# Norms of w by transposes and row sums, zero states left out, and another order of the loop, in a gated slot attention kernel

### What does this kernel compute?

```python
q, k = short_conv(h @ Wq, cq), short_conv(h @ Wk, ck)      # 4 taps, then silu
v, w = short_conv(h @ Wv, cv), l2norm(short_conv(h @ Ww, cv))
g, beta = log_sigmoid(h @ Wf1 @ Wf2), sigmoid(h @ Wb)
def step(carry, xs):
    gt = exp(g_t); bw = b_t * w_t
    Sk = Sk * gt + outer(k_t, bw)
    Sv = Sv * gt + outer(bw, v_t)
    a = softmax((q_t @ Sk) * SCALE)
    return (Sk, Sv), a @ Sv
o = scan(step, zeros, (q, k, v, w, g, beta))               # zero states at each sequence's start
o = o * rsqrt(mean(o * o) + EPS) * norm_w * sigmoid(gate)
x = x + o @ Wo
x = x + quantized_linear(layernorm(x))
```

### What does the change do?

The sums of squares of w, per token, were made by a Square on ScalarE in w's own layout and four products with a column of ones on TensorE. Now TensorE transposes the four chunks of w into a bank (WT), and ScalarE squares each from there with a row sum (`accum_out`). The addition, the power and the product with beta, of which VectorE did the first and the last, are all on GpSimd. The state update at the end of a sequence, whose result was overwritten by zeros, and the product with the zero state at its start are left out. PSUM banks are assigned anew, the waits on them with it, and the steps of a slot have another order on every engine.

```diff
-        PJ = (L[0], O, Z[1], L[0])
-        SSA = (Z[0], O, X[0], Z[1])
+        PJ = (X[1], X[0], X[1], O)
+        SSA = (X[0], X[1], Z[0], Z[1])
...
+        WT = O
...
             def w_norms(n):
-                pe.wait_ge(wsq.handle, wsq.at(n, 1))
...
-                for c in range(C):
-                    t = mm(S[:, 256 + c:257 + c], lhsT=ysq[:, c * P:(c + 1) * P], rhs=ones[:], start=True, stop=True)
+                pe.wait_ge(silu.handle, silu.at(n, 1))
...
+                for c in range(C):
+                    t = tr(WT[:, c * P:(c + 1) * P], y[:, par(n), 3, c * P:(c + 1) * P], eye[:])
                 t.then_inc(wss.handle, 1)
...
             def states(n, c):
...
+                if c == C - 1 and n % UN == UN - 1:
+                    return
...
             def o_products(n, c):
...
-                mm(oc, lhsT=ST[:, par(n), c, P:2 * P], rhs=AE[:, c, INCL:INCL + P], start=True, stop=False)
-                t = mm(oc, lhsT=vc[:, par(n), c, :], rhs=Pn[:, c, :], start=False, stop=True)
+                state = c > 0 or n % UN > 0
+                if state:
+                    mm(oc, lhsT=ST[:, par(n), c, P:2 * P], rhs=AE[:, c, INCL:INCL + P], start=True, stop=False)
+                t = mm(oc, lhsT=vc[:, par(n), c, :], rhs=Pn[:, c, :], start=not state, stop=True)
...
             def w_square(n):
-                act.wait_ge(silu.handle, silu.at(n, 1))
-                act.wait_ge(wss.handle, wss.at(n - 1, 1))
-                fn(ysq[:], y[:, par(n), 3, :], ACT.Square).then_inc(wsq.handle, 1)
+                act.wait_ge(cnat.handle, cnat.at(n - 1, 1))
+                act.wait_ge(wss.handle, wss.at(n, 1))
+                for c in range(C):
+                    fn(ysq[:, c * P:(c + 1) * P], WT[:, c * P:(c + 1) * P], ACT.Square, accum_out=wq[:, c:c + 1]
+                       ).then_inc(wsq.handle, 1)
...
-            def w_norm(n):
-                dve.wait_ge(wss.handle, wss.at(n, 1))
-                TS(cvv[:], S[:, 256:260], 4.0 * L2EPS, None, ALU.add).then_inc(cv.handle, 1)
-
-            def w_factor(n):
...
-                TT(cn[:], cpw[:], beta[:, head(n), x:x + C], ALU.mult).then_inc(cnat.handle, 1)
...
-            def w_power(n):
+            def w_factor(n):
+                pool.wait_ge(wsq.handle, wsq.at(n, 4))
+                gp.tensor_scalar(cvv[:], wq[:], 4.0 * L2EPS, None, ALU.add).then_inc(cv.handle, 1)
                 pool.wait_ge(cv.handle, cv.at(n, 1))
                 gp.tensor_tensor(cpw[:], cvv[:], half[:], ALU.pow).then_inc(cpow.handle, 1)
...
+                gp.tensor_tensor(cn[:], cpw[:], beta[:, head(n), x:x + C], ALU.mult).then_inc(cnat.handle, 1)
```

More of the change, by code:

```diff
@@ L79, in program @@
         X, L, Z, S, O = bank[0:2], bank[2:4], bank[4:6], bank[6], bank[7]
-        PJ = (L[0], O, Z[1], L[0])
-        SSA = (Z[0], O, X[0], Z[1])
[L83 to L91, removed]
+        PJ = (X[1], X[0], X[1], O)
+        SSA = (X[0], X[1], Z[0], Z[1])
+        SSB = (L[1], L[0], Z[1], O)
+        QK = L[0]
+        KVT = (O, Z[1])
+        UT = (L[0], X[0], L[1], Z[0])
+        SU = (X[1], X[0], S, X[1])
+        SCR = (Z[1], Z[0], X[0], L[0])
+        STT, STR, ATR, GT = O, Z[1], Z[1], Z[0]
+        PPD, PPA, PPB = L[1], X[1], L[0]
+        OQ, OUT = L[1], (X[0], L[1])
+        WT = O
         xa = sb("xa", [P, CHUNKS, HID])
@@ L411, in slot @@
                 a, b, c = p, p - 1, p - 2
[L412 to L415, removed]
+                if 0 <= c:
+                    gather_p(c)
                 if a + 2 < BLKS:
@@ L423, in slot @@
                         load_weights(head(a) + 1)
+                if a < BLKS:
+                    spread_a(a)
             load_weights(0)
@@ L516, in project @@
                 if i == 0:
[L517 to L523, removed]
                     if n > 1:
-                        pe.wait_ge(sexp.handle, sexp.at(n - 2, 4))
+                        pe.wait_ge(stupd.handle, stupd.at(n - 2, 4))
                     elif n > 0:
                         pe.wait_ge(expN.handle, expN.at(n - 1, 2))
+                elif i == 1:
+                    if n > 2:
+                        pe.wait_ge(oacc.handle, oacc.at(n - 3, 2))
+                    elif n > 1:
+                        pe.wait_ge(prods.handle, prods.at(n - 2, 3))
+                    elif n > 0:
+                        pe.wait_ge(expN.handle, expN.at(n - 1, 1))
                 elif i == 2:
[L529 to L532, removed]
+                    pe.wait_ge(pevac.handle, pevac.at(n, 2))
                 elif i == 3:
                     if n > 0:
-                        pe.wait_ge(uevac.handle, uevac.at(n - 1, 4))
-                    else:
-                        pe.wait_ge(pevac.handle, pevac.at(n, 2))
+                        pe.wait_ge(kvevac.handle, kvevac.at(n - 1, 1))
+                        pe.wait_ge(vcs.handle, vcs.at(n - 1, 2))
                 for k in range(KT):
@@ L547, in step_sums_a @@
                     if n > 0:
[L548 to L551, removed]
+                        pe.wait_ge(stupd.handle, stupd.at(n - 1, 2))
                     else:
                         pe.wait_ge(pevac.handle, pevac.at(n, 4))
+                elif c == 1:
+                    if n > 1:
+                        pe.wait_ge(pca.handle, pca.at(n - 2, 3))
+                    elif n > 0:
+                        pe.wait_ge(stupd.handle, stupd.at(n - 1, 1))
+                    else:
+                        pe.wait_ge(pevac.handle, pevac.at(n, 6))
                 elif c == 2:
-                    pe.wait_ge(expB.handle, expB.at(n, 2))
+                    if n > 0:
+                        pe.wait_ge(prods.handle, prods.at(n - 1, 2))
                 elif c == 3:
-                    pe.wait_ge(expB.handle, expB.at(n, 1))
+                    pe.wait_ge(expB.handle, expB.at(n, 3))
                 for w, part in ((gh, 0), (gr, 1)):
@@ L565, in step_sums_b @@
                 if c == 0:
-                    pe.wait_ge(pevac.handle, pevac.at(n, 6))
+                    if n > 1:
+                        pe.wait_ge(pdg.handle, pdg.at(n - 2, 1))
+                    elif n > 0:
+                        pe.wait_ge(uevac.handle, uevac.at(n - 1, 6))
                 elif c == 1:
+                    if n > 1:
+                        pe.wait_ge(pcb.handle, pcb.at(n - 2, 1))
+                        pe.wait_ge(ppl.handle, ppl.at(n - 2, 2))
+                    elif n > 0:
+                        pe.wait_ge(uevac.handle, uevac.at(n - 1, 2))
+                elif c == 2:
                     if n > 0:
                         pe.wait_ge(prods.handle, prods.at(n - 1, 1))
[L570 to L575, removed]
                 elif c == 3:
-                    pe.wait_ge(expN.handle, expN.at(n, 1))
+                    pe.wait_ge(wsq.handle, wsq.at(n, 4))
                 for w, part in ((gh, 0), (gr, 1)):
@@ L596, in qk_products @@
                 if c == 0:
[L597 to L600, removed]
+                    if n > 0:
+                        pe.wait_ge(prods.handle, prods.at(n - 1, 4))
+                    else:
+                        pe.wait_ge(expB.handle, expB.at(n, 2))
                 mm(QK[:, c * P:(c + 1) * P], lhsT=y[:, par(n), 1, c * P:(c + 1) * P],
@@ L625, in u_transposes @@
                 if c == 0:
+                    pe.wait_ge(qcs.handle, qcs.at(n, 4))
+                elif c == 1:
+                    if n + 1 < BLKS:
+                        pe.wait_ge(pevac.handle, pevac.at(n + 1, 4))
+                    elif n > 1:
+                        pe.wait_ge(oacc.handle, oacc.at(n - 2, 2))
+                    elif n > 0:
+                        pe.wait_ge(prods.handle, prods.at(n - 1, 3))
+                    else:
+                        pe.wait_ge(expN.handle, expN.at(n, 1))
+                elif c == 2:
+                    if n > 1:
+                        pe.wait_ge(oacc.handle, oacc.at(n - 2, 4))
+                    else:
+                        pe.wait_ge(expB.handle, expB.at(n, 1))
+                elif c == 3:
                     if n > 0:
@@ L651, in states @@
             def states(n, c):
+                if c == 0:
+                    if n + 1 < BLKS:
+                        pe.wait_ge(pevac.handle, pevac.at(n + 1, 6))
+                    elif n > 0:
+                        pe.wait_ge(stupd.handle, stupd.at(n - 1, 4))
+                    else:
+                        pe.wait_ge(expN.handle, expN.at(n, 2))
+                elif c == 1:
+                    pe.wait_ge(uevac.handle, uevac.at(n, 4))
+                elif c == 2:
+                    if n > 1:
+                        pe.wait_ge(rsv.handle, rsv.at(n - 2, 2))
+                    elif n > 0:
+                        pe.wait_ge(stupd.handle, stupd.at(n - 1, 3))
+                elif c == 3:
+                    if n + 1 < BLKS:
+                        pe.wait_ge(expN.handle, expN.at(n + 1, 2))
+                    elif n > 0:
+                        pe.wait_ge(pca.handle, pca.at(n - 1, 3))
```

(181 more changed lines are left out.)

202 lines of the change are left out of this document (57 added, 145 removed).

### What does the profiler show before the change?

One profiled execution on the slowest core, in us unless ns is written; L12 is line 12 of the kernel. 1 busy time (PEld: TensorE's weight loads), 2 busy tenths in 40 slices (PEclk: granted clock), 3 DMA queues, 4 the chain that ended last, 5 costly groups with the idle time before them and its releaser, 6 DMA issues.

```text
span 4165.1 us, 77564 instructions
## 1 busy us (share of the span) xinstructions
PE 3937.2 (95%) x23940; PEld 3146.8 (76%) x23940; DVE 3763.9 (90%) x7303; ACT 3024.4 (73%) x8219; POOL 1036.5 (25%) x1333
## 2 busy tenths in 40 slices
PE   7879999999999999999999999999999999999932
PEld 3358787887878787887878787888878787888831
DVE  6679999999999999999999999999999999999966
ACT  5967777777777777777777777777777777777710
POOL 0022222223232222223222222223232322223210
PEclk9989999999999999999999999999999999999965
DMA  6821111111101111111111111111101111110101
GB/s 180 239 74 42 38 42 42 39 42 39 42 32 49 38 42 42 39 42 39 42 32 49 34 47 42 39 42 39 42 32 49 32 48 42 39 42 32 35 7 40
DMA packets 187053, 202.51 MB, mean 49 GB/s; under 512 B 54432, under 2 KB 133152, under 8 KB 186528
## 3 DMA queue, kind: packets, MB, share of 16 engines
q1 hardware_dynamic: 186656, 197.60, 15.2%
HBM read 152.45 MB, written 44.04 MB: 47 GB/s over the span
## 4 chain that ended last, share of the span: by engine, by line
PE 88%; DVE 5%; issue 3%; ACT 2%; DMA 1%; SPq 1%; POOL 0%; DVEq 0%; POOLq 0%; ACTq 0%
PE bank L539 19%; PE bank L559 6%; PE bank L814 6%; PE bank L702 5%; PE bank L648 5%; PE bank L669 5%; PE bank L579 5%; PE bank L747 3%; PE bank L783 3%; PE bank L766 3%; PE bank L784 3%; PE bank L700 3%; PE bank L755 3%; PE bank L708 3%; PE bank L601 2%
## 5 line engine op out<-in xcount | busy, mean ns | idle before, releaser
L1251 DVE SCALAR_TENSOR_TENSOR y<-xb,cw,y 128x512 f32<-128x512 f32 x1536 | 1143.6, 752 | 47.9 <-ACT y L970 11.7
L539 PE MATMUL bank<-hT,wh 128*128 128x512 f32 x2048 | 966.6, 595 | 36.1 <-DMA hT<-hT_d 36.1
L1599 POOL TENSOR_TENSOR rr<-r,half 128x4 f32<-128x4 f32 x128 | 176.1, 1376 | 2072.0 <-DVE r L1377 2072.0
L989 ACT ACTIVATE ER<-bank 128x512 f32<-128x512 f32 x512 | 306.9, 599 | 371.8 <-PE bank L559 371.8
L539 PEld LDWEIGHTS bank<-hT,wh 128*128 128x128 f32 x2048 | 351.2, 191 | 284.7 <-issue 284.6
L1306 DVE TENSOR_TENSOR pr<-bank,ER 128x512 f32<-128x512 f32 x512 | 340.7, 686 | 46.9 <-PE bank L708 28.7
L969 ACT ACTIVATE xb<-bank 128x512 f32<-128x512 f32 x512 | 305.8, 597 | 71.4 <-PE bank L539 13.2
L1257 DVE SCALAR_TENSOR_TENSOR y<-th,y 128x512 f32<-128x512 f32 x512 | 349.9, 684 | 0.1
L970 ACT ACTIVATE y<-bank,cw 128x512 f32<-128x512 f32 x512 | 348.9, 681 | 0.0
L648 PEld LDWEIGHTS bank<-eye,EL 128*128 128x128 f32 x2048 | 243.4, 141 | 137.9 <-issue 105.0
L978 ACT ACTIVATE th<-y 128x512 f32<-128x512 f32 x512 | 327.1, 639 | 22.0 <-DVE y L1251 8.5
(11 more groups left out here) (157 smaller groups left out, 10079.3 us busy)
## 6 DMA issues: line engine op xcount, KB each, us to landing
hT<-hT_d SPq DMA_DIRECT2D x128, 512.0 KB, 3.5
g_d<-zs SPq DMA_DIRECT2D x64, 512.0 KB, 7.1
gl<-g_d SPq DMA_DIRECT2D x128, 256.0 KB, 3.7
h<-h_d SPq DMA_DIRECT2D x128, 256.0 KB, 4.0
wh<-in_wqkvw SPq DMA_DIRECT2D x16, 512.0 KB, 5.1
Al<-qc SPq DMA_DIRECT2D x512, 1.0 KB
Pn<-pp SPq DMA_DIRECT2D x512, 1.0 KB
xa<-in_x SPq DMA_DIRECT2D x8, 512.0 KB, 8.9
```

The costliest lines, as they stand in the source:

```text
L539: t = mm(PJ[i][:], lhsT=wh[:, hp(n), k, ORDER[i], :], rhs=hT[:, par(n), k, :], start=k == 0, stop=k == KT - 1)
L989: fn(ERs[par(n)][:, c, :], SSA[c][:], ACT.Exp, scale=-1.0).then_inc(expR.handle, 1)
L1251: STT(out=y[:, par(n), w, :], in0=xb[:, w, 1 + j:1 + j + NT], scalar=cw[:, hp(n), w, j:j + 1], in1=y[:, par(n), w, :], op0=ALU.mult, op1=A ...
```

### How fast was the old version?

| what | value |
| --- | --- |
| median of 3 runs | 4165.91 us (4165.59 to 4166.99) |
| profiled execution | 4167.02 us, span 4165.1 us |
| TensorE busy | 3937.2 us, 95% |
| VectorE busy | 3763.9 us, 90% |
| ScalarE busy | 3024.4 us, 73% |
| GpSimd busy | 1036.5 us, 25% |
| chain that ended last | TensorE 88%, VectorE 5%, issue 3%, ScalarE 2% |

### Did it help?

About level: a run takes 0.38% more time than it did.

The changed kernel took 4182.13 us (median of 7 runs, 4178.09 to 4184.73), against 4165.91 us before (4164.67 to 4167.60): a ratio of 1.0038, with a 95% interval of 1.0026 to 1.0050. It is slower, by 16 us or 0.4%, where 64 us less had been forecast.

The account below looks back on a forecast made before the run. TensorE was taken to bound the loop. Savings of 45 us (transposes for norm products), 14 (state updates) and 7 (zero-state products) made 66 us, 4166 - 66 = 4100; the forecast was 4102 us, range 4078 to 4145.

Parts of the forecast that it names:

- TensorE bounds the loop: Loop over 128 blocks: TensorE sets the time, 29.08 us a block, so work leaving its queue shortens the time.
- The four transposes of w: On TensorE, 0.44 us a block instead of 0.79 for eight ones-column passes: 0.35 us less, 45 us over 128 blocks.
- the zero states' work: On TensorE, 32 times each: state update at sequence end, 0.43 us (14 us together); product with zero state, 0.22 (7 us).
- The whole sum: All work taken from TensorE's queue: 66 us together, from 4166 to 4100 us.
- VectorE loses two small operations: On VectorE, a 0.44 us product and a smaller sum go; 26.8 of 28.6 us stay busy, slack near 2 us.
- GpSimd is a quarter busy: On GpSimd: only a quarter of its time is busy; no size in us was given.
- The chains at the block's end: Last four microseconds of a block: gate on VectorE, square on ScalarE, norm and power on GpSimd; 0.5 to 1 us slack.
- The diagonal product behind the last projection: In TensorE's new order, this product moves behind the last projection, giving its operand more time; no size given.
- small gaps on TensorE: On TensorE in the new order: gaps like those of before, or a little less.
- ScalarE goes from 22.1 to 23.9 us a block: On ScalarE, four short activations with reads, 2.4 us, replace a 0.63 us square; still well under the block.
- The rival: VectorE and TensorE wait once more per block, through gate or softmax; 1 us lost gives 4228 us; slower, chance 0.10.

### Why was the prediction wrong?

The forecast was 4102 us; the changed kernel took 4182, slower than the 4166 of before. The main cause is a collision of VectorE and GpSimd over SBUF, in every block. GpSimd's masked product for Ad (qc times a mask, 1.27 us), which before started as soon as its input was there, now comes behind the copies into Al and the splitting of the gates, and so runs while VectorE does the taps (the steps of the short convolution) of the second projection. One tap waits for it and is 0.88 us longer than its median. With that product held until those taps and the silu product behind them were done, and nothing else changed, the kernel took 4104.7 us: 77 us less, 0.6 us in each of 128 blocks.

Point by point:

- TensorE bounds the loop, and what leaves its queue leaves the time: right, where nothing else holds it up. The four transposes of w took 0.44 us a block in place of the norm products' 0.79. Putting the zero states' work back, with the collision away, cost 19.6 us, where 21 had been summed. The whole sum gave 4100 us, and the kernel without the collision took 4104.7; but that they are so near is in part luck. That kernel still had a second loss worth 33 us (the order of ScalarE's reads, below), and it had been freed of an old loss that the sum left in. Before, TensorE started the diagonal product late, by 1.44 us in 14 of 102 blocks, 12 of them at a change of head; that is 0.215 us a block on average, an estimated 28 us in all. In the changed kernel that loss is gone. 4100 + 33 - 28 is 4105. With the second loss away too the kernel took 4071.4 us, against 4100 - 28 = 4072.
- VectorE loses two small operations and keeps about 26.8 us of work in a block, with 2 us to spare: this step failed. The two operations did go, but a tap rose from a mean of 752 ns to 832, about 1 us for the twelve taps of a block. VectorE was busy for 27.6 us of a block of 29.43 (938.6 us of a millisecond, against 938.0 before). Nor was the spare time of use: it lay elsewhere in the block, and the delay reached TensorE. The forecast took durations from the old trace and moved them into a new order, as if an instruction's length did not depend on what GpSimd does beside it.
- GpSimd is a quarter busy, and so of no weight: wrong as a reason. Its load did not matter, its moment did.
- The chains at the block's end, over the gate, the norm and the power, were named as the risk, with 0.5 to 1 us of slack: they held. By the starts of its matmuls TensorE lost nothing there. The loss came in the middle of the block. VectorE's delay passed to its masked product and placement of P, from there to ScalarE's copies and exponentials, and to TensorE, which lost 0.64 us at the third chunk's scores and 0.30 us before the products of P's upper levels.
- The diagonal product behind the last projection, where its operand has more time, and else small gaps on TensorE like those of before: the first half was right, and worth the 28 us above, for which the sum had no term. The second half was wrong, by the collision and by a second, smaller cause. The third chunk's scores share a bank with the first step sums, which ScalarE must read first. With that read one step earlier the kernel took 4150.9 us with the collision and 4071.4 without it, 31 and 33 us less.
- ScalarE goes from 22.1 to 23.9 us a block: too much, it was 22.9.
- The rival had the right shape, VectorE and TensorE waiting for each other once more in each block, but it was put on the gate or the softmax and given one chance in ten.

Where the collision falls decides its price. With GpSimd's old order put back in the changed kernel, it still lengthened three taps to 3.23 us, but ahead of a wait of 0.83 us that VectorE had in any case, and the kernel took 4107.0 us. Put into the kernel before, by moving and holding the same GpSimd product, it made a tap 0.73 us longer in each block; an ordinary block grew by 0.2 us, from 29.09 to 29.29. The whole took only 13 us more, since the move also ended a collision that the old kernel had at each change of head.

### What carries over to other kernels?

When a change reorders steps, lay GpSimd's instructions beside VectorE's in the new order. In these traces VectorE's taps and products with two SBUF inputs and GpSimd's copies and products from SBUF held each other up in the places told of here; let such a pair not meet, or meet where VectorE is about to wait anyway. A blocked instruction showed here as a longer mean and as busy time, not as idle time, so compare the mean of each group before and after, and look for the few long ones among instructions of one form. A sum of rows was right here for the engine that bounds, once nothing held it up; before it is believed, list the waits that the old kernel has and say of each whether it stays. And follow the loop through the other engines with the same care in the middle of the block as at its end.

### What did the runs show of the hardware?

- A tap of 0.75 us on VectorE took up to 1.81 us when GpSimd's product of 1.27 us (two SBUF inputs) had begun before it. Where the collision was put into the kernel before, the tap began 0.05 to 0.35 us behind that product and ended 0.55 to 0.56 us behind its end in each of 102 blocks, however early it had begun. That fits a wait for the product's end, and not two instructions that share the reads. The 0.55 us is less than a free tap's 0.75, so some 0.2 us of a tap's recorded length pass beside the product; no run shows what fills them.
- It goes both ways. GpSimd's copies into Al, which meet the taps of the first projection in the changed kernel, took 643, 633 and 723 ns on average, where they had taken 397, 345 and 291, and three taps beside them stayed at 2.33 us. In each of these meetings of one block the tap had begun 0.18 to 0.34 us before the copy. The Trainium skill, page "SBUF — State Buffer", section "Who interferes with whom", says that the order of issue decides who blocks; these rows agree.
- VectorE's product for AE, which has one input in PSUM, was not slowed beside GpSimd: it took 1223 ns on average with Ad beside it, in the kernel before, and 1224 without, in the changed one.
- The kernel before had such collisions too, at 12 changes of head among 102 blocks, where GpSimd prepares the output weights and comes late: two of VectorE's products took 2.06 us and 1.35 us there, with medians of 1.21 and 0.28, and TensorE lost 1.5 us at the diagonal product by the starts of its matmuls. With Ad moved away from the second of them that loss fell by 1.0 us. The longer products were in the trace of before, and the forecast did not look for them.
